# Graph attention on one core: a drain behind each group of PE's matmuls raises the group's semaphore

## The edit

The last matmul of each group no longer carries the semaphore. A drain of PE follows it, an instruction that waits until all earlier work of the engine is done, and raises the semaphore. It applies to the four groups of each round, and to the turning of probabilities and the weighing of a further visit, which share the helpers; the scores of a further visit are as before.

```diff
             def turn_rows(k, b):
                 for j in range(CPP // 2):
                     two = XS[:, (k * CPP + 2 * j) * D:(k * CPP + 2 * j + 2) * D]
-                    last = pe.transpose(psXc[b][:, j * P:(j + 1) * P], two, ident[:, :])
-                last.then_inc(tx_done, 1)
+                    pe.transpose(psXc[b][:, j * P:(j + 1) * P], two, ident[:, :])
+                pe.drain().then_inc(tx_done, 1)
 
             def turn_probs(probs, ps, done):
                 for j in range(CPP):
-                    last = pe.transpose(ps[:, j * P:(j + 1) * P], probs[:, j * P:(j + 1) * P], ident[:, :])
-                last.then_inc(done, 1)
+                    pe.transpose(ps[:, j * P:(j + 1) * P], probs[:, j * P:(j + 1) * P], ident[:, :])
+                pe.drain().then_inc(done, 1)
 
             def weigh(k, pt, ps, done):
                 for j in range(CPP):
-                    last = pe.matmul(ps, pt[:, j * P:(j + 1) * P], xs(k, j), start=(j == 0), stop=(j == CPP - 1))
-                last.then_inc(done, 1)
+                    pe.matmul(ps, pt[:, j * P:(j + 1) * P], xs(k, j), start=(j == 0), stop=(j == CPP - 1))
+                pe.drain().then_inc(done, 1)
...
                 if on(1):
                     pe.wait_ge(mask_done, vv)
                     pe.wait_ge(u_done, vv)
-                    pe.matmul(psSc[1 - a][:, :], Ubuf[1 - a][:, :], XT[(J - 1) % 3][:, :], start=True, stop=True).then_inc(s_done, 1)
+                    pe.matmul(psSc[1 - a][:, :], Ubuf[1 - a][:, :], XT[(J - 1) % 3][:, :], start=True, stop=True)
+                    pe.drain().then_inc(s_done, 1)
```

## The computation

```python
Q = jnp.einsum('nf,hfd->hnd', x, Wq)
K = jnp.einsum('nf,hfd->hnd', x, Wk)
V = jnp.einsum('nf,hfd->hnd', x, Wv)
s = jnp.einsum('hef,hef->eh', Q[:, receiver], K[:, sender]) * scale
m = jax.ops.segment_max(s, receiver, num_segments=n)
p = jnp.exp(s - m[receiver])
denom = jax.ops.segment_sum(p, receiver, num_segments=n)
alpha = p / denom[receiver]
msg = alpha.T[:, :, None] * V[:, sender]
agg = jax.vmap(lambda mh: jax.ops.segment_sum(mh, receiver, num_segments=n))(msg)
out = jnp.nan_to_num(agg.mean(axis=0))
return x + out @ Wout
```

## The kernel as it stood

| | before |
|---|---|
| median of 3 runs | 2710.73 us (2707.82 to 2714.51) |
| profiled execution | 2710.4 us |
| span of the profile | 2708.7 us |
| PE busy | 2117.5 us (78%) |
| weight loads (PEld) busy | 1558.9 us (58%) |
| VectorE (DVE) busy | 1772.0 us (65%) |
| ScalarE (ACT) busy | 1300.3 us (48%) |
| GpSimd (POOL) busy | 1931.1 us (71%) |
| mean granted clock of TensorE | 0.727 |

### Profiler output for the unedited kernel

How to read it: one execution, slowest core, us unless ns; L and a number is a source line. 1 busy time by engine, 2 the same in 40 slices (tenths; PEclk the granted TensorE clock), 3 DMA queues, 4 the chain that set the end, 5 groups by cost and what they waited for, 6 DMA issues and landing times.

```text
span 2708.7 us, 65777 instructions
## 1 busy us (share of the span) xinstructions
PE 2117.5 (78%) x18911; PEld 1558.9 (58%) x18912; DVE 1772.0 (65%) x6022; ACT 1300.3 (48%) x3789; POOL 1931.1 (71%) x2644
## 2 busy tenths in 40 slices
PE   1878888886887777878879787878878787777875
PEld 1767777774555555545556555555555555555555
DVE  7988888878556555555655565555555656665568
ACT  2544444436445444454545455444444544554443
POOL 2777777767767777777777777777777777777730
PEclk9999999967666667676675666566675767776567
DMA  3776666621212212212212212212212212222101
GB/s 91 244 215 213 208 210 214 211 66 32 44 34 44 44 37 44 44 37 44 44 37 44 44 36 44 44 36 44 44 36 44 45 35 44 45 38 42 36 16 25
DMA packets 175637, 196.23 MB, mean 72 GB/s; under 512 B 95203, under 2 KB 97939, under 8 KB 173265
## 3 DMA queue, kind: packets, MB, share of 16 engines
q1 hardware_dynamic: 125078, 138.90, 18.4%
q0 software_dynamic: 50048, 51.35, 10.2%
HBM read 184.87 MB, written 5.25 MB: 70 GB/s over the span
## 4 chain that ended last, share of the span: by engine, by line
POOL 40%; PE 25%; issue 19%; DVE 8%; DMA 6%; DVEq 1%; ACT 1%; POOLq 0%; ACTq 0%; SPq 0%
POOL XS L528 38%; DMA XS<-x_dram,dst_bs 6%; PE psN L1245 3%; PE psM L1245 3%; PE psV L1369 3%; PE psM L1369 2%; PE psS L1410 2%; PE psV L1236 2%; PE psX L1236 2%; DVE O L817 1%; PE psT L1364 1%; PE psX L1359 1%; PE psA L1230 1%; PE psN L1359 1%; DVE XS L758 1%
## 5 line engine op out<-in xcount | busy, mean ns | idle before, releaser
L528 POOL DMA_INDIRECT XS<-x_dram,dst_bs x1564 | 1493.0, 955 | 484.3 <-issue 446.5
L814 DVE SCALAR_TENSOR_TENSOR l_st<-l_st,alpha,rsum 64x1 f32 x782 | 170.0, 217 | 555.8 <-PE psV L1369 275.7
L1410 PE MATMUL psS<-XT,Ubuf 96*128 96x512 f32 x522 | 418.8, 898 | 14.8 <-ACT Ubuf L1095 14.8
L1369 PEld LDWEIGHTS psV<-XS,PT 128*128 128x128 f32 x1568 | 290.8, 276 | 1.7 <-ACT PT L1144 1.7
L1369 PE MATMUL psV<-XS,PT 128*128 128x64 f32 x1568 | 290.0, 351 | 0.7 <-ACT PT L1144 0.7
L1369 PEld LDWEIGHTS psM<-XS,dst_bs 128*128 128x128 f32 x1560 | 284.2, 272 | 2.0 <-ACT dst_bs L1144 1.5
L886 DVE TENSOR_REDUCE rmax<-psS 128x1 f32<-128x512 f32 x391 | 270.2, 691 | 20.5 <-PE psS L1410 5.5
L1369 PE MATMUL psM<-XS,dst_bs 128*128 128x64 f32 x1560 | 282.7, 346 | 0.7 <-ACT dst_bs L1144 0.7
L1359 PEld LDWEIGHTS psN<-ident,XS 128*128 128x128 f32 x390 | 57.7, 186 | 389.5 <-issue 389.1
L1359 PEld LDWEIGHTS psX<-ident,XS 128*128 128x128 f32 x392 | 58.9, 184 | 384.5 <-issue 383.2
L1144 ACT COPY PT<-psT 128x512 f32<-128x512 f32 x196 | 114.7, 585 | 343.8 <-PE psT L1364 343.4
(11 more groups left out here) (280 smaller groups left out, 4338.5 us busy)
## 6 DMA issues: line engine op xcount, KB each, us to landing
big<-in_edge_attr_2x SPq DMA_DIRECT2D x195, 512.0 KB, 4.2
big<-dst_turned SPq DMA_DIRECT2D x49, 512.0 KB
XS<-x_dram,dst_bs POOLq DMA_INDIRECT x1564, 2.4
O<-codes_dram SPq DMA_DIRECT2D x200, 6.0 KB
x_dram<-x SPq DMA_DIRECT2D x12, 128.0 KB, 1.9
out<-big SPq DMA_DIRECT2D x12, 128.0 KB
codes_dram<-O SPq DMA_DIRECT2D x3, 384.0 KB
big<-in_src SPq DMA_DIRECT2D x1, 768.0 KB
```

Source lines behind the costliest of these rows:

```text
L528: pool.indirect_dma_start(xs(k, j), None, x1_dram, bass.IndirectOffsetOnAxis(ap=idx2[b % SB][:, k * CPP + j:k * CPP + j + 1], axis=0)).the ...
L814: dve.scalar_tensor_tensor(out=ls, in0=ls, scalar=al[half], in1=rs[half], op0=ALU.mult, op1=ALU.add)
L1369: last = pe.matmul(ps, pt[:, j * P:(j + 1) * P], xs(k, j), start=(j == 0), stop=(j == CPP - 1))
L1410: pe.matmul(psSc[1 - a][:, :], Ubuf[1 - a][:, :], XT[(J - 1) % 3][:, :], start=True, stop=True).then_inc(s_done, 1)
```

## On the chip

The edit cost 31.7% of the run time.

The kernel with the drains takes 3577.57 us (median of 10 runs, 3574.24 to 3582.95) against 2713.34 us for the kernel before (median of 10 runs, 2707.82 to 2724.17). The ratio is 1.3174, with a 95% interval of 1.3152 to 1.3197: 864 us slower.

What follows compares the result with a forecast made beforehand. It took GpSimd's gathers, 5.06 us per chunk, to bound the attention stage, with PE just under at 4.9 us; some 20 us of slot waits and 4 us of tail drains gave about 2735 us, range 2711 to 2810 us.

Steps and rivals of the forecast that it cites:

- That the gathers set the pace before, and PE had slack: Attention stage: GpSimd's gathers take 5.06 us per chunk; PE's four groups take 4.59 us at the low clock.
- That the overlap between groups is lost: PE's rounds: each drain keeps the next group from running into the end of the one before; four drains per chunk.
- Its size: Per drain on PE: 0.3 us at the low clock, 0.2 us at the high one; rounds of 5.8 and 3.1 us.
- That the clock stays as granted before, or rises where PE idles more: Attention stage: granted 0.6 to 0.7, low two thirds of the time; or idling PE gets the high clock more often, 2714 us.
- the way to no change: PE idles more and may get the high clock more often; the ring hides all but the tail, 2714 us; within 0.3%: 0.33.
- The sum: PE's average round in the attention stage: 2/3 x 5.8 + 1/3 x 3.1 = 4.9 us, just under the gathers' 5.06.
- The strongest case against the forecast that the prediction gave: Clock unchanged, drain 0.4 us: PE sets the pace at 5.3 us or more, time passes 2800 us; no separate chance given.

## Afterwards

### Why the prediction was wrong

**The cause, outright.** The four drains per round made PE the slowest engine of the attention stage, by two effects together: they lengthen PE's round at the low clock from 4.59 to 6.80 us and more, and they keep the clock at that low level through the whole stage (granted 0.50; 0.66 before). GpSimd's gathers need 5.06 us per chunk ((1493.0 + 484.3) / 391 of the page before), and a PE round shorter than that costs nothing. Either effect alone leaves it shorter: 4.59 us at the low clock without drains, and 4.29 to 4.85 us with four drains in the three rounds at the high clock that one experiment showed. Now the stage takes 7.20 us per chunk, and GpSimd idles 848.9 us more before its gathers, waiting for slots that VectorE frees only after PE's weighing; the whole kernel is 864 us slower (3577.57 us, ratio 1.3174). With a bare drain behind each group and the semaphore back on the last matmul it took 3583.77 us, so it is the drain that costs and not its semaphore. With 2.14 us more matmul work per round instead of the 2.21 us of the drains it took 2710.77 us, no more than before.

**That the gathers set the pace before, and PE had slack: right.** With one drain behind the turning of the gathered rows PE's low-clock round was 5.03 us, just under 5.06, and the time did not move (ratio 1.0017, 0.9999 to 1.0034).

**That the overlap between groups is lost: right. Its size: wrong, about half of what was measured.** The prediction took 0.3 us for a drain at the low clock, from groups that stood alone in the trace before, and 1.2 us for four; at the high clock it took 0.2 us, and 0.8 for four. They cost 0.31 us behind the turned rows, 0.45 behind the weighing, 0.75 behind the turned probabilities and 0.70 behind the scores, 2.21 us in all. At the high clock they cost nearly as much, about 2.0 us in the shortest of the three rounds (4.29, where the prediction had 2.3 us of work). A group that stands alone shows only how long its end takes and how long the start of the next. The two dear drains are those with sequencer work behind them: the branch of the further visits, and the register loads and waits at the head of a round. Before, the next group followed without a pause, so this work had been done while matmuls were still running. That it is what makes the two drains dearer is read from the chain of waits, where the branch stands behind the drain; no run moved it away, so it is not shown. The Trainium skill (TensorE: Matmul & The Clock Gate, Step-by-step: what each phase is for) says that weights of a later matmul are loaded while the current one runs, and that the sequencer goes on without waiting for a matmul to leave the array. For the weights the trace agrees: after the change the weight load of the weighing and its first matmul start together (1500.49 and 1500.50 us), before it the load starts 0.21 us ahead (1504.58 and 1504.79).

**That the clock stays as granted before, or rises where PE idles more: wrong, and the worse step.** The prediction kept the low clock at two thirds of the time, and offered a PE that idles more and gets the high clock more often as the way to no change. It is the other way round, and the trace before had it. Consecutive stretches of 10 us of the kernel before, with PE's busy us first and the granted clock third from the end:

```profile
1660.00:1670.00 10.00, 10.00 (x34) 6.68 (x32) 6.14 (x26) 5.26 (x17) 7.56 (x9) 0.50 0.13 28
1670.00:1680.00 10.00, 9.18 (x33) 6.55 (x32) 5.46 (x21) 4.59 (x16) 7.56 (x9) 0.50 0.43 82
1680.00:1690.00 10.00, 5.95 (x33) 3.86 (x32) 6.79 (x26) 6.30 (x21) 7.56 (x9) 0.94 0.14 28
1690.00:1700.00 10.00, 8.32 (x32) 5.70 (x32) 4.77 (x21) 3.83 (x13) 7.56 (x9) 0.57 0.14 28
```

PE works nearly without a stop at the low clock, then the clock is high, PE is done early and waits for gathers (2.20 and 2.39 us in that stretch), and the clock falls again. The rise does not come at once: from 1656.22 to 1670.25 us PE worked without a stop and the clock stayed low. But the pattern holds for the stage: between 1000 and 2400 us the clock rose 45 times, and PE idled 1.12 us on average in the 10 us ahead of a rise and 3.87 us ahead of a fall, against 2.04 in any 10 us. So before the change the clock was a help that came when PE fell behind: a late PE does not pause, gets the high clock and catches up. The Trainium skill (TensorE: Matmul & The Clock Gate, What's actually happening) puts it as "the default state is throttled, and activity releases the throttle". The trace agrees in kind: 2.14 us more work per round raised the granted clock of the stage from 0.66 to 0.93, and drains of nearly the same length lowered it to 0.50. A PE that drains four times per round falls behind and still does not get the high clock: it is late because it pauses. That the pauses themselves keep the clock down is the reading that fits all the runs; the experiments show it for drains against work, not for every kind of pause.

**The sum.** The prediction had 2/3 x 5.8 + 1/3 x 3.1 = 4.9 us for the average round, under 5.06, and 2735 us. With the size of the drains right and the clock as before it would have been 2/3 x 6.80 + 1/3 x 4.29 = 5.96 us, an estimate whose 4.29 comes from one round at the high clock in the experiment with the score matmul three times; that is 0.90 us per chunk over the gathers, some 350 us. So by this estimate the size of the drains alone puts the forecast out of its range, and the clock makes up the rest of the 864. With the clock at its low level all the time it is 6.80 to 7.34 us per round, and with the further visits the 7.20 that were measured per chunk. The strongest case against the forecast that the prediction gave, a drain of 0.4 us with an unchanged clock and a time over 2800 us, pointed the right way, but it too left the clock as it was.

**The edge.** Two drains per round, behind the turned rows and the weighing, make a low-clock round of 5.38 us, more than the gathers', and cost only 1.5% (2751.61 us), since the clock still rises (0.67 in the stage). With a third, behind the turned probabilities, the clock stays at 0.50 and the kernel takes 21.4% more than before (3289.97 us). With all four, 2.14 us of further work per round cost their full length (4409.82 us). So the slack of PE was worth more than its 0.47 us at the low clock, as long as the clock could answer.

**What stays open.** That four drains would be hidden at the high clock was seen in three single rounds (4.29, 4.43 and 4.85 us against 5.06) and not in a whole stage; a still longer group of scores, four matmuls in a row, was not measured. Why one drain behind the scores (2795.93 us, clock 0.58) costs more than two behind the turned rows and the weighing (2751.61 us, clock 0.67) is open as well, and so is what makes the third drain tip the clock: its number, its length or its place.

### What to carry to other kernels

Do not put a drain where the last matmul can raise the semaphore: it costs what the sequencer and the weight loads did ahead, 0.3 to 0.75 us each here, most at the two places that have a branch or register work behind them. When a change adds pauses to PE, do not hold the granted clock fixed: look in the trace at what PE did before each rise and fall, and work out the round at the low clock alone; if it is longer than the round of the engine that sets the pace, the slack seen at the mean clock may be gone. Here two drains went over that line and cost 1.5%, three cost 21.4%.

### What the runs showed of the hardware

Work for PE can be free where an equal pause is not: a stage took the same time with 2.14 us more matmul work per round of 5.06 us, as the granted clock went from 0.66 to 0.93, and 42% more with 2.21 us of drains (7.20 against 5.06 us per chunk).

The clock was lost suddenly as drains were added: it was 0.66, 0.67, 0.50 and 0.50 in the stage with one (behind the turned rows), two, three and four drains per round. One drain behind the scores alone gave 0.58, so the place counts and not only the number. Issuing the score matmul twice (3.42 us without a stop) did not raise it beside four drains; three times (5.13 us) raised it only now and then (0.52).

A drain of PE costs nearly the same time at either clock: a round with four of them was 2.2 us longer than its work at 1.2 GHz (6.80 against 4.59) and about 2.0 us longer at 2.4 GHz in the shortest of the three rounds seen there (4.29 against 2.3, half of 4.59).
